# Grouped attentions: the masks of six of eight groups multiplied into the weights by VectorE, values and turning back one group later

### What is the reference?

```python
scores = jnp.einsum('bhqd,bhkd->bhqk', q, k) / np.sqrt(HD).astype(np.float32)
scores = jnp.where(mask, scores, jnp.float32(-1e+30))
probs = jax.nn.softmax(scores, axis=-1)
return jnp.einsum('bhqk,bhkd->bhqd', probs, v)
# global: causal = i[:, None] >= i[None, :]
# local:  diff = i[:, None] - i[None, :]; mask = (diff >= 0) & (diff < WIN)
```

### What was edited?

For groups 0 to 5 the mask matmuls are left out, and VectorE multiplies the weights in `pT` by a mask of ones and zeros after the exponential. Groups 6 and 7 keep the mask matmuls. The values of a pair, their move and their turning back stand one group later in the order of TensorE and ScalarE, and in the local attention each of the first three values has one `keep_warm` matmul ahead of it.

```diff
+    AFTER = 6
...
                 for k, rows, j in heads:
-                    nc.tensor.matmul(ps_s(g)[:, k, W0:W], kT[rows, P:SEQ], qT[rows, j, P:SEQ], start=False, stop=True, skip_group_check=True)
-                for k in range(2):
+                    last = nc.tensor.matmul(ps_s(g)[:, k, W0:W], kT[rows, P:SEQ], qT[rows, j, P:SEQ], start=False, stop=True, skip_group_check=True)
+                for k in range(2 if g >= AFTER else 0):
...
             def values(j):
-                pe.wait_ge(e_ready, 2 * j + 2)
+                if 2 * j < AFTER:
+                    pe.wait_ge(masked_ready, 2 * j + 2)
+                else:
+                    pe.wait_ge(e_ready, 2 * j + 2)
...
                 scores(g)
-                if g in (2, 4, 6):
+                if g in (3, 5, 7):
+                    if local:
+                        keep_warm(nc, m, 5, 1)
                     values(g // 2 - 1)
-                if g in (3, 5, 7):
-                    turn_back(g // 2 - 1)
+                if g in (4, 6):
+                    turn_back(g // 2 - 2)
+            turn_back(2)
 
             keep_warm(nc, m, 5, 2 if local else 3)
             values(3)
...
-                if g in (2, 4, 6):
+                if g in (3, 5, 7):
                     move_values(act, g // 2 - 1)
...
+            def cover(g):
+                dve.wait_ge(e_ready, g + 1)
+                if local:
+                    part, by = pT[:, g % 4, :, 0:W], m.window_mask[:, 0:W].unsqueeze(1).to_broadcast([P, 2, W])
+                else:
+                    part = pT[:, g % 4, :, 0:W].rearrange("p k (b f) -> p k b f", f=P)[:, :, 0:3:2, :]
+                    by = m.causal_mask.unsqueeze(1).unsqueeze(1).to_broadcast([P, 2, 2, P])
+                nc.vector.tensor_tensor(part, part, by, ALU.mult).then_inc(masked_ready, 1)
+            for g in range(5):
+                cover(g)
             for j in range(4):
...
+                if j == 0:
+                    cover(5)
```

More of the change, by code:

```diff
@@ L576, in grouped_attention @@
             sem(k) for k in ("k_ready", "q_ready", "kT_turned", "qT_turned", "kT_ready", "qT_ready"))
+        masked_ready = sem("masked_ready")
         consts_ready, base_ready, normed_ready, third_ready = (sem(k) for k in ("consts_ready", "base_ready", "normed_ready", "third_ready"))
```

### What does the profiler show before the change?

The page is one execution under the profiler, slowest core; times in us unless marked ns, Lnnn a source line. Parts: engine busy times, 40 slices in busy tenths (PEclk is TensorE's granted clock), DMA queues, the critical chain, the costliest instruction groups (busy, mean ns, idle before and its releaser), DMA issues.

```text
span 335.1 us, 6555 instructions; the slowest of 8 cores (333.0 to 335.1 us)
## 1 busy us (share of the span) xinstructions
PE 309.6 (92%) x2362; PEld 266.6 (80%) x2362; DVE 188.4 (56%) x627; ACT 151.3 (45%) x332; POOL 63.3 (19%) x78
## 2 busy tenths in 40 slices
PE   0998999999999899898999999899899998999986
PEld 0997588688899777688989997688799996876574
DVE  4877126135676499767662140578755136669266
ACT  2327823733361566142243545675335451535722
POOL 1032971811179300010000010000010002210010
PEclk9999999999999999999999999999999999999999
DMA  5991000009820000046000001754200000000000
GB/s 110 309 278 40 2 2 1 2 2 332 243 86 1 2 0 0 2 174 205 1 2 1 2 0 53 219 168 105 86 3 0 2 2 1 0 2 0 2 3 16
DMA packets 9336, 20.61 MB, mean 61 GB/s; under 512 B 1076, under 2 KB 7384, under 8 KB 8664
## 3 DMA queue, kind: packets, MB, share of 16 engines
q1 hardware_dynamic: 9304, 20.19, 19.7%
HBM read 16.90 MB, written 3.28 MB: 60 GB/s over the span
## 4 chain that ended last, share of the span: by engine, by line
PE 65%; DVE 16%; DMA 5%; issue 5%; ACT 3%; DVEq 2%; POOLq 1%; POOL 1%; SPq 0%; ACTq 0%; PEldq 0%
PE psum L1181 9%; PE psum L142 7%; PE psum L97 4%; PE psum L1026 3%; PE psum L37 3%; PE psum L39 3%; PE psum L38 3%; DMA a_scratch<-a_pos 2%; PE psum L2046 2%; PE psum L2121 2%; DMA a_shifted<-a_scratch 2%; DVE X L1371 2%; PE psum L111 1%; PE psum L604 1%; PE psum L1507 1%
## 5 line engine op out<-in xcount | busy, mean ns | idle before, releaser
L142 PE MATMUL psum<-w_columns 128*128 128x128 f32 x278 | 41.4, 289 | 0.6 <-DVE a_q_plain L1952 0.4
L142 PEld LDWEIGHTS psum<-w_columns 128*128 128x128 f32 x278 | 37.1, 203 | 1.8 <-issue 1.3
L97 PE MATMUL psum<-w_columns 128*128 128x128 f32 x260 | 31.3, 276 | 0.0
L97 PEld LDWEIGHTS psum<-w_columns 128*128 128x128 f32 x260 | 30.1, 192 | 0.0
L1224 ACT ACTIVATE m2b_hid<-psum,w_columns 128x256 f32<-128x256 f32 x32 | 12.7, 475 | 13.2 <-PE psum L39 13.2
L1224 ACT ACTIVATE m2a_hid<-psum,w_columns 128x256 f32<-128x256 f32 x32 | 12.7, 475 | 13.2 <-PE psum L39 13.2
L37 PE MATMUL psum<-turned_high,m_w_high 128*128 128x256 f32 x60 | 18.0, 300 | 0.0
L39 PE MATMUL psum<-turned_high,m_w_low 128*128 128x256 f32 x60 | 16.8, 280 | 0.0
L38 PE MATMUL psum<-turned_low,m_w_high 128*128 128x256 f32 x60 | 16.8, 279 | 0.0
L185 POOL TENSOR_TENSOR a_xn_inv<-a_xn_var,w_columns 128x1 f32<-128x1 f32 x6 | 3.4, 570 | 70.4 <-DVE a_xn_var L175 70.4
L37 PE MATMUL psum<-turned_high,m_up_high 128*128 128x256 f32 x52 | 15.5, 298 | 1.1 <-DVE m1b_silu L1097 0.7
(11 more groups left out here) (589 smaller groups left out, 774.2 us busy)
## 6 DMA issues: line engine op xcount, KB each, us to landing
a_scratch<-a_pos SPq DMA_DIRECT2D x8, 384.0 KB, 3.3
shared<-in_m_w SPq DMA_DIRECT2D x1, 2048.0 KB, 9.2
w_m_w<-in_m_w SPq DMA_DIRECT2D x1, 2048.0 KB
a_shifted<-a_scratch SPq DMA_DIRECT2D x8, 256.0 KB, 3.0
shared<-in_m_up SPq DMA_DIRECT2D x1, 1792.0 KB, 10.8
w_a_w<-in_a_w SPq DMA_DIRECT2D x1, 1536.0 KB, 13.2
w_a_w_rel<-in_a_w_rel SPq DMA_DIRECT2D x1, 1024.0 KB, 7.1
w_a_w<-in_m_pick SPq DMA_DIRECT2D x1, 896.0 KB, 13.4
```

The costliest lines, as they stand in the source:

```text
L97: last = nc.tensor.matmul(m.psum[:, bank, 0:P], m.ident, m.ones, start=True, stop=True)
L142: nc.tensor.matmul(m.psum[:, bank, 0:P], m.ident, m.ones, start=True, stop=True)
```

### How long did it take before?

| | |
|---|---|
| median of 3 runs | 338.51 us (337.91 to 339.86) |
| profiled execution | 337.23 us, span 335.1 us on the slowest core |
| PE busy | 309.6 us (92%) |
| DVE busy | 188.4 us (56%) |
| ACT busy | 151.3 us (45%) |
| granted TensorE clock | 1.000 on all 8 cores |
| L2321, a VectorE product elsewhere, 128x512 f32 with one operand in PSUM | mean 690 ns |

### Faster or slower?

Run time went up by 6.5%.

| | before | after |
|---|---|---|
| median | 339.19 us (337.91 to 340.62, 4 runs) | 360.18 us (358.94 to 363.16, 4 runs) |
| profiled execution's span | 335.1 us | 357.8 us |
| mean granted TensorE clock of a core | 1.000 | 0.943 to 0.966 |
| first exponential of the global attention to output projection of the local one, median of 8 cores | 36.6 us | 55.8 us |

The change makes the kernel slower: ratio 1.0646, 95% interval 1.059 to 1.0701, some 21 us. 19.2 us of it (55.8 - 36.6) lie in the two attentions: 36.6 us became 55.7 to 56.2 us on seven cores and 53.1 us on core 0.

The account below looks back on a forecast made before the run. TensorE was taken to bound both attentions, with ScalarE the limit after the change. Stepping the waits through saved about 0.55 us in the global and 0.45 us in the local attention: 338.5 - 1.0 = 337.5 us, range 336.3 to 339.2 us.

Parts of the forecast that it names:

- TensorE sets the pace before: Both attentions, first scores to last values: TensorE runs without a gap, 2.46 us per pair global, 2.29 local; ScalarE needs less.
- A product of VectorE costs about 0.7 us, and two of them and a division fit a pair of groups: Between exponential and values: about 0.7 us for 128x512, 0.75 us for 128x576; two and a division still fit a pair.
- TensorE without the mask matmuls needs 1.8 and 1.6 us a pair, at full clock: Global and local attention: dropping mask matmuls saves 0.65 and 0.70 us a pair, making ScalarE the limit near 2.15 and 1.8.
- The end of each attention costs 0.4 to 0.8 us more: Third move and turning back come behind the last exponential with TensorE idle, 0.4 to 0.8 us the old order lacked.
- The strongest other side: TensorE gets the lower clock, or GpSimd's work slows VectorE's products; a few us, about 341 us; slower by over 0.5%: 0.12.

### Why was the prediction wrong?

The forecast was 337.5 us with the end in 336.3 to 339.2 us and 12% for slower; the kernel took 360.18 us. The main cause is a pair of costs of equal size, each shown by itself: TensorE on its lower clock through most of both attentions, 8 to 9 us over the two together, and VectorE's products held up beside GpSimd, 8 to 9 us over the two together. From the first exponential of the global attention to the output projection of the local one the kernel before took 36.6 us and the changed one 55.8 us. With TensorE's waits filled by unread matmuls the clock stayed at 1.0 and the same stretch took 47.0 us; with GpSimd's large passes left out instead (their results set to zero in an earlier stage), 46.9 us; with both, 38.9 us. The last 2.3 us over the kernel before were not taken apart; the new order alone, with all masks on TensorE, cost 1.7 us.

**TensorE sets the pace before: right.** In the kernel before, the chain ran through TensorE without a gap from the second exponential on, 2.46 and 2.29 us per pair of groups in the global and the local attention, and ScalarE's exponentials kept their 0.81 and 0.65 us in every run.

**A product of VectorE costs about 0.7 us, and two of them and a division fit a pair of groups: wrong, the first step that failed.** The price was taken from a 128x512 product with one operand in PSUM. Alone, the new product has just that, 0.69 us with GpSimd quiet in all six of the global attention. Beside GpSimd's subtractions of 128x1024 elements and its 128x1792 cast it took a median of 1.98 us and up to 2.85 us, so that two products alone outlast a pair, and four stand in the chain for 9.40 us. In the local attention the first two, beside GpSimd's 128x576 products, stand in the chain for 4.57 us. The timeline of before had GpSimd busy from 32.5 us to past the last values; the sum was made as if it were idle. The Trainium skill, page "SBUF — State Buffer", section "SBUF: two separate sides", says that a VectorE operation with two SBUF inputs and a GpSimd operation that reads SBUF take turns on one shared pair of ports, each for a whole instruction. The traces agree in kind: 0.69 us against up to 2.85 us for the same product, and GpSimd's four subtractions grew from 8.22 to 9.09 us.

**TensorE without the mask matmuls needs 1.8 and 1.6 us a pair, at full clock: wrong, the second step that failed.** The mask matmuls had kept TensorE busy for 2.80 to 3.00 of every 3 us while the exponentials ran. Without them, even with 0.69 us products and no wait over 0.9 us, the granted clock fell to 0.5 some 2 to 4 us after the first exponential and stayed there for 10 to 14 us in each attention (17 us in the changed kernel itself, on all cores but one), while the 128x256 value matmuls went from 391 to 634 ns. With the new order but all masks on TensorE the clock held and the kernel took 340.46 us. With the masks on VectorE, GpSimd quiet and 11 unread matmuls put into each attention it held too, and 8.0 us came back. The Trainium skill, page "TensorE: Matmul & The Clock Gate", Part 1, says that the clock is either full or half and follows how busy the engine has been lately. The traces agree on the two levels, 1.00 before the fall and 0.50 after it; but at 0.50 the clock stayed low in windows in which the profile has TensorE busy for 3.00 of 3 us.

**The end of each attention costs 0.4 to 0.8 us more: right.** The new order alone added 0.65 us to the global attention and 1.2 us to the local one, 0.7 us of the latter being its three extra unread matmuls at 0.22 us.

**The strongest other side: named, but priced far too low.** The prediction named both mechanisms, the lower clock and products slowed beside GpSimd, as alternatives, a few us either way, about 341 us, and gave all slower outcomes 12%. They came together, at 8 to 9 us each. What failed here was the price: the clock did not fall for the length of a wait of at most 3.4 us but for 10 to 17 us per attention, and slow products add up one behind the other, since each set of values needs two more.

What stays open: why the clock falls here and not before. The fillers shortened TensorE's waits and added 128x128 matmuls at once, so the runs do not tell apart whether the waits or the kind of work between them let it fall. Open is also whether fewer unread matmuls than 11 per attention would hold the clock, and so whether VectorE's products could win anything with GpSimd's passes elsewhere. With 11 the stretch was 38.9 us against 36.5 us with the masks on TensorE and GpSimd equally quiet. A kernel with GpSimd's passes moved to another stage and its results kept was not tried.

### What carries over to other kernels?

Before moving work to VectorE, look at what GpSimd does in the same microseconds: a product of two SBUF operands priced 0.69 us alone took a median of 1.98 us and up to 2.85 us beside GpSimd passes over SBUF. Before taking matmuls off TensorE in a stage where it waits on others, count what they kept going: here 4 us of matmuls saved turned into two stretches at half clock and 8 us lost. When a clock is suspected, fill the waits with unread matmuls sized from a duration in the trace; 34 of them, 7.79 us for a wait of 3.4 us, became the chain themselves.

### What did the runs show that was not expected?

- The lower clock came without any long wait: with GpSimd's large passes left out, the longest wait of TensorE between 42 and 60 us was 0.9 us on the slowest core, and the clock there was 0.50 from 45 to past 57 us. It stayed low in windows where TensorE was busy for 3.00 of 3 us.
- The two costs hardly overlapped: 8.1 us for the products held up beside GpSimd at full clock, 8.0 us for the clock without contention, and 16.9 us for both (55.8 - 38.9).
- The length of the low clock shows in the time of a single core: on core 0 of the changed kernel it lasted 23.9 us in all instead of 34.2 us, and the stretch was 53.1 us instead of 55.7 to 56.2 us.
- Even GpSimd's small operations grow beside VectorE's products: a 128x12 scaling took 0.60 us in the changed kernel and 0.27 us before.
